# A three-attention decoder layer on one core: the last attention's maxima, its fillers and the end of the program in another order

## The chip, the cores and the metric

The kernel runs on one core of one Trainium2 chip. The metric is the device time of one execution in microseconds (us). A core has a matrix engine (PE, with PEld for its weight loads), VectorE (DVE), ScalarE (ACT), GpSimd (POOL) and SyncE (SP, whose queue issues the DMAs here). Each engine runs its own list of instructions in order, and they meet through semaphores only.

## What the reference computes

A decoder layer on 16 sequences of 256 tokens with 256 features: three attentions, each added to its input and normalised.

```python
x = _layernorm(x + attn1(x))             # 16 heads of 16; causal window of 128 and a prefix of 16 keys
x = _layernorm(x + attn2(x, ctx_1024))   # one head of 256 over the context, causal
x = _layernorm(x + ffn(x))               # below
# ffn: tokens in 4 blocks of 64; block e keeps 256 / 2**e features of its norm;
#      q, k, v from them, softmax attention with 8 heads of 32 over all 256 tokens,
#      an output product over 256 / 2**e features, bo, and x again
```

## The kernel before

One sequence is one unit of work, and the work on it is cut into four stages that lie on successive steps of one software pipeline: P (projections of attention 1 and their split in three bf16 parts), A (attention 1, one step later), B (attention 2, two steps later; with C1, the projections of attention 3) and C (the rest of attention 3, three steps later). Step t runs P of sequence t, A of t-1, B and C1 of t-2 and C of t-3, interleaved by hand on every engine. There are 19 steps: 0 to 3 are written out, 4 to 13 are a loop of two steps a round, 14 to 18 are written out. Steps 3 to 15 hold all stages; step 16 has no P, step 17 ("second last", called draining) B, C1 and C, step 18 ("last") C alone. The order on each engine is the order of the code in its `run(t, odd)`.

Names that the change and the prediction touch:

- PE: `A2_scores` (L931, L923, L926) writes attention 1's scores for their row maxima; `V2_projection` (L870, misc<-W2v,CT); `Pq`, `Pk` (L864, acc<-XT,W, four matmuls each) and `Pv` (L870, misc<-W,XT, in quarters); `C2_first` (L953) and `C2_last` (L963) write attention 3's scores for their maxima; `S2` (L995 to L1002) the scores of attention 2, `turn_P2` (L1019) turns its probabilities, `Y2_product` (L1028 to L1030) is its cross product; `turn_max` (L972) and `turn_max3` (L981) turn the maxima of attentions 1 and 3 into rows; `C3_scores(t, k)` (L1044, L1047) writes attention 3's transposed scores for key half k, `C3_products` (L1071) their products; `scores` (L1096 to L1104) and `products` (L1124, L1129) do the same for attention 1; `Z` (L878, misc<-CST,Z) turns B's second norm for C1; `keep_busy` (L939) issues matmuls whose result nobody reads.
- DVE: `rest1_of` (L724) is the subtraction that makes the second bf16 part, i = 0 for queries and 1 for keys. `maxima3_first` (L671), `maxima3_last` (L677) and `split_max3` (L683, L685) are attention 3's maxima, L798 to L804 those of attention 2; `copy_max3` (L690) and `copy_max` (L695) copy the turned rows, `spread_max` (L701) spreads them; L820 to L652 are Y2 and its norm's moments; `divide3` (L749, L752).
- ACT: `high_part` (L510), `mid_part` (L490), exponentials of attention 2 (L553), of attention 3 (L570, L573) and of attention 1 (L584, twelve a step), `copy_V1` (L519), L531 the evacuation V_plain of attention 3's values; `norm_end(2, Y2, Z2, ...)` (L497, Z<-Y) gives Z.
- POOL: `low_part` (L426), the roots of the norms (L433, L437), and after them `select` (L413, L418), which masks attention 1's exponentials, in this order.
- SP: the parts go out to DRAM as six copies a step (`bounce_out`, L343) and come back as the stacked queries Q1 and keys K1 (L350). SP takes them in order: three for the queries, the stack of queries, three for the keys, the next inputs, the stack of keys. `A2_scores` of the next step waits for both stacks.

Of the kernel before, what the change touches and what calls it, by code (L numbers as in the profile page):

```python
# [77 lines left out]
def build(nc, xT, x, ctxT, consts, w1_qkvT, w1_oT, w2_q, w2_k, w2_vT, b2, bv2, w3_qT, w3_kT, w3_vT,  # L78
          w3_oT, b3, bv3, bo3, out):
    with ExitStack() as ctx:  # L80
# [168 lines left out]
        def draining(t):  # L249

            return fixed(t) and t - LAG["A"] >= NB

# [232 lines left out]
        def _(act):  # L485
# [37 lines left out]
            def run(t, odd):  # L523
# [23 lines left out]
                if on("P", t):  # L547
                    high_part(t, 0, "Pq")
                    mid_part(rest1, parts1, evac1, N_EV1 * t + 1, mid1, 0)
# [14 lines left out]
                if on("P", t):  # L564
                    mid_part(rest1, parts1, evac1, N_EV1 * t + 2, mid1, 1)
                for k in range(2):
# [8 lines left out]
                    if on("P", t) and k == 0:  # L575
                        copy_V1(t, odd)
                    if on("B", t) and k == 1:
                        norm_end(2, Y2, Z2, b, z2_ready, root=1)
                for j in range(N_T1):
# [31 lines left out]
        def _(dve):  # L611
# [150 lines left out]

            def run(t, odd):
# [25 lines left out]
                if on("A", t):  # L789
                    split_max(nmax1, nmaxp1, H1, max1, N_SC1 * a + N_SC1, msplit1, 2 * a)  # L790
                if on("P", t) and not early(t):
                    rest1_of(t, 0, "Pq")
                if on("C", t):
                    maxima3_first(c, (0, 1))
                if on("B", t):
                    dve.wait_ge(proj2, 4 * b + 4)
                    for q, (lo, hi) in enumerate(((0, 128), (128, 384))):
                        nc.vector.tensor_reduce(nmax2[:, q:q + 1], bank_of("S2")[:, lo:hi], AX.X, ALU.max,  # L798
                                                negate=True).then_inc(max2, 1)
                    dve.wait_ge(max2, 4 * b + 2)  # L800
                    dve.wait_ge(rows2, 3 * b + 3)
                    nc.vector.tensor_tensor(nmaxr2[:], nmax2[:], row2[:], ALU.subtract).then_inc(max2, 1)
                    dve.wait_ge(max2, 4 * b + 3)
                    nc.vector.scalar_tensor_tensor(out=bias2[:], in0=nmaxr2[:], scalar=1.0 / 16.0, in1=row2_16[:],  # L804
                                                   op0=ALU.mult, op1=ALU.add).then_inc(max2, 1)
                if on("C", t):
                    maxima3_first(c, (2, 3))
                    maxima3_last(c)
                    split_max3(c)
                if on("A", t):  # L810
                    copy_max(mrow1, "mT1", mrows1, a + 1, mcopy1)
                if on("C", t):
                    copy_max3(c)
# [578 lines left out]
```

## Time and profile before

| | |
|---|---|
| median of 3 runs | 701.69 us (701.48 to 705.61) |
| the profiled execution | 703.16 us, span 701.4 us |
| granted TensorE clock, mean over the span | 0.983 of full speed |
| busy: PE, DVE, ACT, POOL | 648.3, 495.2, 351.1, 279.0 us |
| one step in the middle of the program | 39.9 us (mean of two) |

Rows of a timeline give the start in us from the span's start, the duration, engine, source line, operation, out<-in with shapes, and in brackets the idle time of the engine just before with what ended it. Rows that follow each other with one form are merged ("x4"); starts show spacing, since matmuls overlap and their ends are modelled. The chain of waits is the work that ended last, followed back: start, duration, engine, output and line. The clock is full at 2.4 GHz (1.00) or half (0.50, 1.2 GHz).

### The profile page before, as it was taken

What the parts mean: (1) busy time and instruction counts of PE and PEld (TensorE: products, weight loads), DVE (VectorE), ACT (ScalarE), POOL (GpSimd) and SP (SyncE); (2) the same over time, 40 slices, a digit from 0 to 9 for tenths busy, and PEclk for the clock granted to TensorE, in tenths of its full rate; (3) what the DMA queues carried; (4) which work ended last, traced back from release to release, by engine and by line L of the source; (5) the groups of instructions that cost most, each with busy time, mean ns of one, the idle gap of its engine ahead of it and who ended that gap; (6) DMA issues with size and microseconds to landing.
All of it is one profiled execution on the core that took longest, in us unless ns stands there. A gap on an engine that the chain in (4) does not pass through costs nothing.

```text
span 701.4 us, 17895 instructions
## 1 busy us (share of the span) xinstructions
PE 648.3 (92%) x6118; PEld 466.7 (67%) x6138; DVE 495.2 (71%) x1820; ACT 351.1 (50%) x788; POOL 279.0 (40%) x492
## 2 busy tenths in 40 slices
PE   7888899999999999999999999999999999979875
PEld 5546667767767777667767776677776776656553
DVE  4657386868678687778778777778878686856352
ACT  2134546464555646465464646465464646435331
POOL 3133445344234445334334544434344534414320
PEclk9899999999999999999999999999999999999998
DMA  8843325160613325070513426061432516000000
GB/s 276 227 150 101 111 67 161 48 195 30 194 50 105 105 78 162 31 209 30 170 56 93 131 72 168 31 199 41 133 93 73 155 45 182 32 17 16 1 16 16
DMA packets 46893, 71.38 MB, mean 102 GB/s; under 512 B 3760, under 2 KB 39280, under 8 KB 43760
## 3 DMA queue, kind: packets, MB, share of 16 engines
q1 hardware_dynamic: 46832, 70.67, 34.2%
q8 instruction: 26, 0.43, 0.2%
q14 instruction: 35, 0.29, 0.1%
HBM read 41.30 MB, written 29.36 MB: 101 GB/s over the span
## 4 chain that ended last, share of the span: by engine, by line
PE 59%; DVE 19%; issue 9%; ACT 7%; POOL 3%; DVEq 1%; ACTq 0%; POOLq 0%
PE misc L864 6%; PE acc L864 6%; PE acc L1124 4%; PE misc L870 4%; PE row_ps L931 4%; PE col_ps L1096 3%; ACT PT L584 3%; PE misc L1148 3%; PE row_ps L864 2%; PE row_ps L953 2%; PE misc L1002 2%; DVE Q L701 2%; DVE nmax L671 2%; PE acc L1071 2%; POOL rstd L433 2%
## 5 line engine op out<-in xcount | busy, mean ns | idle before, releaser
L433 POOL TENSOR_TENSOR rstd<-vare,minus_half 128x2 f32<-128x2 f32 (+1 forms) x48 | 38.7, 806 | 199.0 <-DVE nmean L643 150.5
L716 DVE CUSTOM_DVE_ANT_0 unused<-row_ps,CST 128x256 f32<-128x256 f32 x256 | 92.6, 419 | 8.1 <-issue 7.8
L426 POOL TENSOR_TENSOR parts<-rest,parts 128x512 bf16<-128x512 f32 x32 | 42.2, 1319 | 135.3 <-ACT parts L490 135.3
L418 POOL TENSOR_SCALAR_AFFINE_SELECT PT<-PT 128x512 f32<-128x512 f32 x128 | 81.9, 640 | 0.0
L584 ACT ACTIVATE PT<-col_ps 128x512 f32<-128x512 f32 x128 | 69.7, 602 | 12.0 <-PE col_ps L1098 11.9
L749 DVE RECIPROCAL rsum<-acc 128x128 f32<-128x128 f32 (+1 forms) x64 | 36.9, 615 | 48.8 <-PE acc L1071 48.7
L864 PE MATMUL acc<-XT,W 128*128 128x256 f32 x256 | 68.9, 388 | 0.1
L706 DVE TENSOR_REDUCE nmax<-row_ps 128x4 f32<-128x512 f32 x64 | 43.3, 680 | 22.8 <-PE row_ps L926 22.7
L931 PE MATMUL row_ps<-K,Q 96*128 96x256 bf16 x256 | 49.7, 275 | 2.8 <-DVE nmax L716 2.2
L413 POOL TENSOR_TENSOR pool_fence<-minus_half 128x1 f32<-128x1 f32 x128 | 24.9, 194 | 68.5 <-ACT PT L584 67.7
L584 ACT ACTIVATE PT<-row_ps 128x512 f32<-128x512 f32 x64 | 38.4, 600 | 24.9 <-PE row_ps L1104 24.9
L864 PEld LDWEIGHTS acc<-XT,W 128*128 128x128 f32 x256 | 46.3, 194 | 6.7 <-DMA W<-in_w_qkvT 1.0
L1096 PE MATMUL col_ps<-Q,K 128*128 128x256 bf16 x256 | 47.8, 279 | 2.1 <-DVE Q L701 0.4
L870 PE MATMUL misc<-W2v,CT 128*128 128x256 f32 x128 | 39.6, 395 | 4.1 <-ACT V_plain L531 2.0
L724 DVE TENSOR_TENSOR rest<-acc,parts 128x512 f32<-128x512 f32 x32 | 22.0, 687 | 27.3 <-ACT parts L510 20.3
L1124 PE MATMUL acc<-PT,V 128*32 128x256 f32 x512 | 41.0, 392 | 0.0
L570 ACT ACTIVATE PT<-col_ps 128x320 f32<-128x320 f32 x64 | 22.8, 408 | 34.7 <-PE col_ps L1047 34.7
L497 ACT ACTIVATE X<-Y,shift,rstd 128x256 f32<-128x256 f32 x32 | 17.5, 593 | 42.2 <-POOL shift L437 42.2
L631 DVE BATCH_NORM_STATS2 stats<-Y 128x6 f32<-128x256 f32 x96 | 36.1, 418 | 1.6
L1071 PE MATMUL acc<-PT,V 128*32 128x64 f32 (+3 forms) x512 | 37.2, 274 | 0.0
L931 PEld LDWEIGHTS row_ps<-K,Q 96*128 96x128 bf16 x256 | 21.0, 98 | 24.3 <-DVE nmax L716 13.7
L490 ACT ACTIVATE parts<-rest 128x512 bf16<-128x512 f32 x32 | 20.1, 629 | 32.7 <-DVE rest L724 32.7
(167 smaller groups left out, 1704.2 us busy)
## 6 DMA issues: line engine op xcount, KB each, us to landing
stacks_dram<-parts SPq DMA_DIRECT2D x32, 384.0 KB, 4.0
Q<-stacks_dram SPq DMA_DIRECT2D x16, 768.0 KB, 5.6
K<-stacks_dram SPq DMA_DIRECT2D x16, 768.0 KB, 6.0
stacks_dram<-parts SPq DMA_DIRECT2D x32, 256.0 KB, 3.5
XT<-in_xT SPq DMA_DIRECT2D x16, 256.0 KB, 3.4
stacks_dram<-parts SPq DMA_DIRECT2D x32, 128.0 KB, 2.5
XR<-in_x SPq DMA_DIRECT2D x16, 256.0 KB, 2.7
CT<-in_ctxT SPq DMA_DIRECT2D x16, 256.0 KB, 3.2
```

The lines of the kernel that those rows point to most:

```text
L418: nc.gpsimd.affine_select(p, p, [[0, 4], [1, P]], ALU.is_ge, fill_zero, base=0, channel_multiplier=-1).then_inc(select1, 1)
L426: nc.gpsimd.tensor_tensor(parts[:, i, 2, :, :].rearrange("p m t -> p (m t)"), rest[:, i, :], parts[:, i, 1, :, :].rearrange("p m t -> p (m ...
L433: nc.gpsimd.tensor_tensor(rstd[:, i:i + norms, :], vare[:, i:i + norms, :], minus_half[:, 0:2 * norms].rearrange("p (n q) -> p n q", q=2), ...
L584: nc.scalar.activation(PT1[:, j // 3, j % 3, :], BANKS[COL_BANKS1[j % 3]], ACT.Exp, scale=0.25).then_inc(exp1, 1)
L706: nc.vector.tensor_reduce(dst, row_ps[:, (j + 1) % 2, :].rearrange("p (h k) -> p h k", h=heads), AX.X, ALU.max, negate=True).then_inc(done, 1)
L716: last = nc.vector.tensor_tensor_reduce(unused[:, h, :], row_ps[:, (j + 1) % 2, u * S:u * S + S], mask_last[:], -1.0, 3.0e38, ALU.add, ALU ...
L864: return mm(bank_of(fill)[:, m * S:m * S + n], w[:, k, m * P:m * P + P], xt[:, k, 0:n], start=(k == 0), stop=(k == 1), skip_group_check=True)
L870: last = mm(bank_of(fill)[:, q * D:q * D + D], xt[:, k, q * P:q * P + P], w[:, k, 0:D], start=(k == 0), stop=(k == 1))
L931: last = mm(bank[:, u * S:u * S + S], q1[0:MROW, h, P:S], k1[0:MROW, h, :], start=True, stop=True)
L1071: last = mm(acc[32 * u:32 * u + 32, half, i, 0:n], w, PT3[:, k, u, col:col + n], start=(k == 0 and i == 0), stop=(k == 1), skip_group_chec ...
L1096: mm(bank[:, u * S:u * S + S], k1[:, h, 0:P], q1[:, h, :], start=(u == 0), stop=False, skip_group_check=True)
L1124: mm(bank[32 * u:32 * u + 32, :], v1[:, 0, 4 * g + u, :], p[:, u // 2, (u % 2) * S:(u % 2) * S + S], start=even, stop=False, skip_group_ch ...
```

## The change

- PE: `Pq(0)` moves from place 6 to place 2 among attention 1's scores, and `V2_projection` from places 2 to 5 to places 3 to 6. `C2_first` comes after one matmul pair of `Pk` in place of two; `C2_last` comes ahead of `Pk(2)` and `Pk(3)`. `Pv(2)` and `Pv(3)` come ahead of `C3_scores(t, 0)`, and `Y2_product` between the two `C3_scores`, save in the draining steps. `Z` moves behind `scores(1, 1)`, in step 2 behind `scores(2, 2)`.
- DVE: attention 3's maxima all come ahead of `rest1_of(t, 0)`, attention 2's maxima between `maxima3_first(c, (2, 3))` and `maxima3_last`, `copy_max3` ahead of `copy_max`.
- ACT: both `mid_part` come later, the first after PT2 and the second among attention 3's exponentials. Z's norm is issued after two of attention 1's exponentials, in step 2 after seven.
- Last step: PE no longer waits for `v3_plain` ahead of its fillers; these write bank m0 in place of m1, and three of them come ahead of `C2_last`.

No operation of the computation is added or removed; the last step has three more matmuls of `keep_busy`.

PE, step 3, from the end of attention 3's scores to its transposed scores (W,XT is `Pv` on L870 and `Pk` on L864; CST,P is `turn_P2`; the two rows with nmaxp are the turned maxima; V,PT is `Y2_product`; col_ps<-Q,K opens `C3_scores`). Before:

```order
L864 MATMUL acc<-XT,W 128x256 x2
L963 MATMUL row_ps<-K,Q 128x256 x2
L870 MATMUL misc<-W,XT 128x256 x2
L1019 MATMUL misc<-CST,P 128x128 x3
L972 MATMUL row_ps<-identb,nmaxp 32x128 x2
L981 MATMUL row_ps<-identb,nmaxp 128x128 x2
L1028 MATMUL misc<-V,PT 128x256
L1029 MATMUL misc<-V,PT 128x256
L1030 MATMUL misc<-V,PT 128x256
L1044 MATMUL col_ps<-Q,K 128x256
```

After (line numbers are 11 higher):

```order
L974 MATMUL row_ps<-K,Q 128x256 x2
L875 MATMUL acc<-XT,W 128x256 x2
L881 MATMUL misc<-W,XT 128x256 x2
L1030 MATMUL misc<-CST,P 128x128 x3
L983 MATMUL row_ps<-identb,nmaxp 32x128 x2
L992 MATMUL row_ps<-identb,nmaxp 128x128 x2
L881 MATMUL misc<-W,XT 128x256 x2
L1055 MATMUL col_ps<-Q,K 128x256
```

`C2_last` now stands ahead of the last two of `Pk`, two quarters of `Pv` stand where the three rows of `Y2_product` stood, and those three stand behind the ten rows of `C3_scores(t, 0)`.

ACT, step 3, from attention 2's turned probabilities to attention 1's first exponentials (L510 is `high_part`, L490 `mid_part`, L570 and L573 attention 3's exponentials, L519 `copy_V1`, Z the norm, L584 attention 1's exponentials). Before:

```order
L561 ACTIVATE PT<-misc 128x384
L490 ACTIVATE parts<-rest 128x512
L570 ACTIVATE PT<-col_ps 128x320
L570 ACTIVATE PT<-col_ps 128x256
L573 ACTIVATE PT<-row_ps 128x2x192
L519 ACTIVATE V<-misc 128x32x16
L570 ACTIVATE PT<-col_ps 128x320
L570 ACTIVATE PT<-col_ps 128x256
L573 ACTIVATE PT<-row_ps 128x2x192
L497 ACTIVATE Z<-Y,shift,rstd 128x256 x2
L584 ACTIVATE PT<-col_ps 128x512 x2
```

After (line numbers are 3 or 4 higher):

```order
L564 ACTIVATE PT<-misc 128x384
L494 ACTIVATE parts<-rest 128x512
L573 ACTIVATE PT<-col_ps 128x320
L573 ACTIVATE PT<-col_ps 128x256
L576 ACTIVATE PT<-row_ps 128x2x192
L494 ACTIVATE parts<-rest 128x512
L523 ACTIVATE V<-misc 128x32x16
L573 ACTIVATE PT<-col_ps 128x320
L573 ACTIVATE PT<-col_ps 128x256
L576 ACTIVATE PT<-row_ps 128x2x192
L588 ACTIVATE PT<-col_ps 128x512 x2
L501 ACTIVATE Z<-Y,shift,rstd 128x256 x2
```

The first `mid_part`, which stood ahead of attention 2's exponentials, now stands behind PT, the second behind three exponentials, and Z behind the first two exponentials of attention 1.

The diff, with pure shifts of lines left out. First the helper that names step 2, and ACT:

```diff
+        def first_Z(t):
+
+            return fixed(t) and t == LAG["B"]
...
                 if on("P", t):
                     high_part(t, 0, "Pq")
-                    mid_part(rest1, parts1, evac1, N_EV1 * t + 1, mid1, 0)
...
                 if on("P", t):
-                    mid_part(rest1, parts1, evac1, N_EV1 * t + 2, mid1, 1)
+                    mid_part(rest1, parts1, evac1, N_EV1 * t + 1, mid1, 0)
                 for k in range(2):
...
                     if on("P", t) and k == 0:
+                        mid_part(rest1, parts1, evac1, N_EV1 * t + 2, mid1, 1)
                         copy_V1(t, odd)
-                    if on("B", t) and k == 1:
+                for j in range(N_T1):
+                    if on("B", t) and j == (7 if first_Z(t) else 2):
                         norm_end(2, Y2, Z2, b, z2_ready, root=1)
-                for j in range(N_T1):
```

DVE, where `maxima2(b)` holds the removed block of attention 2's maxima (L796 to L805) unchanged:

```diff
+            def maxima2(b):
+                dve.wait_ge(proj2, 4 * b + 4)
...
+                if on("C", t):
+                    maxima3_first(c, (0, 1))
+                if on("B", t) and draining(t):
+                    maxima2(b)
+                if on("C", t):
+                    maxima3_first(c, (2, 3))
+                if on("B", t) and not draining(t):
+                    maxima2(b)
+                if on("C", t):
+                    maxima3_last(c)
+                    split_max3(c)
                 if on("P", t) and not early(t):
                     rest1_of(t, 0, "Pq")
                 if on("C", t):
-                    maxima3_first(c, (0, 1))
-                if on("B", t):
-                    dve.wait_ge(proj2, 4 * b + 4)
...
-                if on("C", t):
-                    maxima3_first(c, (2, 3))
-                    maxima3_last(c)
-                    split_max3(c)
+                    copy_max3(c)
                 if on("A", t):
                     copy_max(mrow1, "mT1", mrows1, a + 1, mcopy1)
-                if on("C", t):
-                    copy_max3(c)
```

PE:

```diff
-                    if 2 <= j <= 5 and on("B", t):
-                        V2_projection(t, j - 2)
-                    if j == 6:
+                    if j == 2:
                         Pq(0)
+                    if 3 <= j <= 6 and on("B", t):
+                        V2_projection(t, j - 3)
...
                 Pk(0)
+                if on("C", t):
+                    C2_first(t)
                 Pk(1)
-                if on("C", t):
-                    C2_first(t)
                 if on("C", t) and last_one:
                     C1_v(t)
                 if on("B", t):
                     S2(t)
+                if last_one:
+                    pe.wait_ge(ln3, N_LN3 * (NB - 2) + 4)
+                    keep_busy(3, "m0")
+                if on("C", t):
+                    C2_last(t)
                 Pk(2)
                 Pk(3)
-                if on("C", t):
-                    C2_last(t)
-                if last_one:
-                    pe.wait_ge(v3_plain, NB)
...
                 if last_one:
-                    keep_busy(5, "m1")
+                    keep_busy(5, "m0")
                 if on("C", t):
                     turn_max3(t)
-                if on("B", t):
+                Pv(2)
+                Pv(3)
+                if last_one:
+                    keep_busy(2, "m0")
+                if on("B", t) and draining(t):
+                    Y2_product(t)
+                if on("C", t):
+                    C3_scores(t, 0)
+                if on("B", t) and not draining(t):
                     Y2_product(t)
                 if last_one:
-                    keep_busy(2, "m1")
-                if on("C", t):
-                    C3_scores(t, 0)
-                Pv(2)
-                Pv(3)
-                if last_one or second_last:
+                    keep_busy(3, "m0")
+                if second_last:
                     keep_busy(3, "m1")
...
-                if on("C1", t) and not draining(t):
-                    Z(t)
...
                 scores(1, 1)
+                if on("C1", t) and not draining(t) and not first_Z(t):
+                    Z(t)
...
                 scores(2, 2)
+                if on("C1", t) and first_Z(t):
+                    Z(t)
...
                 if last_one:
-                    keep_busy(10, "m1")
+                    keep_busy(10, "m0")
```

## Rows read from the trace of the kernel before

**Rows 1.** Part 1 of the page: busy us, share, instructions.

```profile
PE 648.3 (92%) x6118; PEld 466.7 (67%) x6138; DVE 495.2 (71%) x1820; ACT 351.1 (50%) x788; POOL 279.0 (40%) x492
```

**Rows 2.** Chain of waits, one loop step: start, us, engine, output, line.

```profile
302.59 0.60 DVE nmax L677
303.73 0.30 PE row_ps L981 x2
...
310.92 0.59 ACT Z L497
```

**Rows 3.** Timeline of PE, the same step and the next one's first scores.

```profile
297.44 0.48 PE L953 MATMUL row_ps<-K,Q 32*128 32x256 f32 x2
...
302.61 0.49 PE L1019 MATMUL misc<-CST,P 128*128 128x128 f32 x3
303.24 0.28 PE L972 MATMUL row_ps<-identb,nmaxp 128*32 128x128 bf16 x2
...
303.85 0.65 PE L1028 MATMUL misc<-V,PT 128*128 128x256 f32 x2
...
305.30 0.48 PE L1044 MATMUL col_ps<-Q,K 32*128 32x256 f32 x2
...
306.23 1.13 PE L870 MATMUL misc<-W,XT 128*128 128x256 f32 x4
307.49 0.48 PE L1044 MATMUL col_ps<-Q,K 32*128 32x256 f32 x2
...
323.97 0.39 PE L926 MATMUL row_ps<-K,Q 96*128 96x128 bf16 x4
```

**Rows 4.** Timeline of ACT, the same step.

```profile
298.77 0.63 ACT L490 ACTIVATE parts<-rest 128x512 bf16<-128x512 f32 x1 [0.76 <-DVE rest L724]
...
303.14 0.49 ACT L561 ACTIVATE PT<-misc 128x384 f32<-128x384 f32 x1 [0.34 <-PE misc L1019]
...
310.42 1.09 ACT L497 ACTIVATE Z<-Y,shift,rstd 128x256 f32<-128x256 f32 x2 [0.79 <-POOL shift L437]
311.42 1.06 ACT L584 ACTIVATE PT<-col_ps 128x512 f32<-128x512 f32 x2
```

**Rows 5.** Timeline of DVE, the same step, attention 2's maxima.

```profile
300.26 0.62 DVE L798 TENSOR_REDUCE nmax<-misc 128x1 f32<-128x128 f32 x2 [0.33 <-PE misc L1002]
```

**Rows 6.** Timelines of PE and DVE in step 16, which has no P.

```profile
615.65 0.48 PE L953 MATMUL row_ps<-K,Q 32*128 32x256 f32 x2
...
616.79 1.29 DVE L671 TENSOR_REDUCE nmax<-row_ps 128x2 f32<-128x512 f32 x2 [0.79 <-PE col_ps L953]
```

**Rows 7.** Groups of instructions, PE's V2 projection: shapes, busy, mean ns, idle before, enders.

```profile
L870 PE MATMUL misc<-W2v,CT 128*128 128x256 f32 x128 | 39.6, 395 | 4.1 <-ACT V_plain L531 2.0 <-issue 1.9
```

**Rows 8.** Stacks: SP's timeline, landing times of L350, busy by stretch (DMA share, GB/s last).

```profile
302.37 0.33 SPq L350 DMA_DIRECT2D Q<-stacks_dram  x1
...
309.98 0.33 SPq L350 DMA_DIRECT2D K<-stacks_dram  x1
...
DMA to landing us min/median/max: 5.2/5.8/8.7
...
307.00:309.00 2.00, 1.87 (x45) 1.39 (x45) 1.89 (x10) 1.50 (x5) 0.21 (x1) 1.00 0.97 336
```

**Rows 9.** Timelines of POOL and PE in step 2, which has no C.

```profile
71.42 0.20 POOL L437 TENSOR_TENSOR shift<-rstd,nmean 128x4 f32<-128x4 f32 x1
...
73.94 0.64 POOL L418 TENSOR_SCALAR_AFFINE_SELECT PT<-PT 128x512 f32<-128x512 f32 x1
...
76.44 0.72 PE L1124 MATMUL acc<-PT,V 128*32 128x256 f32 x8
```

**Rows 10.** Timelines of DVE and PE in the last step.

```profile
680.64 0.23 DVE L685 TENSOR_TENSOR nmaxp<-nmax,nmaxp 128x64 bf16<-128x64 f32 x1
...
681.42 1.91 PE L939 MATMUL misc<-idle_work 128*128 128x512 bf16 x4 [2.08 <-ACT V_plain L531]
683.13 0.42 PE L981 MATMUL row_ps<-identb,nmaxp 128*128 128x128 bf16 x2
```

More of the change, by code:

```diff
@@ L761, in norm_XN @@
                                             ALU.mult, ALU.add).then_inc(xn_ready, 1)
+            def maxima2(b):
+                dve.wait_ge(proj2, 4 * b + 4)
+                for q, (lo, hi) in enumerate(((0, 128), (128, 384))):
+                    nc.vector.tensor_reduce(nmax2[:, q:q + 1], bank_of("S2")[:, lo:hi], AX.X, ALU.max,
+                                            negate=True).then_inc(max2, 1)
+                dve.wait_ge(max2, 4 * b + 2)
+                dve.wait_ge(rows2, 3 * b + 3)
+                nc.vector.tensor_tensor(nmaxr2[:], nmax2[:], row2[:], ALU.subtract).then_inc(max2, 1)
+                dve.wait_ge(max2, 4 * b + 3)
+                nc.vector.scalar_tensor_tensor(out=bias2[:], in0=nmaxr2[:], scalar=1.0 / 16.0, in1=row2_16[:],
+                                               op0=ALU.mult, op1=ALU.add).then_inc(max2, 1)
             def run(t, odd):
@@ L793, in run @@
                 if on("C", t):
-                    maxima3_first(c, (0, 1))
-                if on("B", t):
-                    dve.wait_ge(proj2, 4 * b + 4)
[L797 to L805, printed above, removed]
-                if on("C", t):
-                    maxima3_first(c, (2, 3))
-                    maxima3_last(c)
-                    split_max3(c)
+                    copy_max3(c)
                 if on("A", t):
                     copy_max(mrow1, "mT1", mrows1, a + 1, mcopy1)
-                if on("C", t):
-                    copy_max3(c)
                 if on("P", t) and not early(t):
@@ L1241, in run @@
                 Pk(0)
-                Pk(1)
                 if on("C", t):
                     C2_first(t)
+                Pk(1)
                 if on("C", t) and last_one:
```

## The prediction

> **What bounds the kernel now.** I read the page's busy shares first, then the chain of waits over the loop steps, then the timelines of PE, ACT, DVE and SP of one loop step, last those of steps 2, 16 and 18. PE is busy for 92% of the span [rows 1], but that counts overlapped tails. The chain shows what a step waits for outside PE: DVE's maxima of attention 3 end at 303.19 (302.59 and 0.60), PE turns them, and the norm of Y2 goes over POOL's root to ACT's Z at 310.92 [rows 2]. The timeline of PE has its idle time in one place, between 302.61 and 307.49 [rows 3]. The three transposes of turn_P2 start at 302.61 and the next instruction at 303.24, 0.63 later, though their row ends after 0.49 and holds a modelled tail of some 0.15: 0.3 is the wait for attention 3's last maxima, whose bank the turned maxima reuse. From there to 303.73 are 0.49 for two short transposes whose row is 0.28 with its tail: about 0.37 of waiting for the split maxima. The four matmuls of Pv at 306.23 need about 0.97 (their row of 1.13 less the tail) and the next scores come 1.26 later: 0.29 of waiting for attention 3's exponentials. Together 0.96 us. On ACT the matching place is the idle 0.79 ahead of Z, with twelve exponentials queued behind Z that do not need it [rows 4].
>
> **The step, part by part.** C2_last moves ahead of two matmul pairs of Pk, and DVE no longer puts the 0.7 us subtraction ahead of the maxima, so attention 3's maxima end about 1.2 us earlier. The two waits in front of the turned maxima, 0.67 us, go. What is late next? C2_first starts one pair, 0.43, earlier: 297.01 in place of 297.44 [rows 3]. Step 16 shows how soon DVE can follow: 1.14 us after the start of C2_first [rows 6], so at 298.15. Four reductions, two of which take 1.29 with 0.08 of overlap [rows 6], end at 300.6. Only then come attention 2's maxima, which began at 300.26 [rows 5]: 0.3 late. The row of turn_P2 shows no wait today [rows 3]; taking its slack as 0.2, the new order costs 0.1 of new waiting. Behind it on PE stand the turned maxima, on ACT the high part of the keys; both wait 0.1 longer.
>
> Then Pv's last quarters (about 0.97) cover DVE's copy of the turned maxima, C3_scores(0) follows, and Y2_product, 1.45 long (303.85 to 305.30 [rows 3]), covers the exponentials that C3_scores(1) waits for, about 1.1 us after their scores. That removes the 0.29. PE's net: 0.96 less 0.1, so 0.86. Y2_product itself ends within 0.1 us of where it ended, so Z is ready at about 310.4 as before. Here ACT's new order counts: with PE 0.86 earlier, attention 1's first two exponentials are ready from about 309.2 and fill the idle 0.79 and the 0.5 before it; what follows Z starts with the third one at 311.42 [rows 4], and two exponentials at 0.48 spacing are 0.96. PE says 0.86, ACT 0.96; I take 0.9. The rest of the step (products, attention 3's division, C4, the divisions of attention 1) hangs on these and shifts whole. Steps 3 to 16 are 14: 12.6 us. Bounds: 0 if both new orders find other waits, 1.2 if the new wait does not show and ACT's later waits go too.
>
> The subtraction of the queries starts about 4.6 us later, mid_part behind PT2 at about 303.7 rather than 298.77 [rows 4]: this is the price side, hidden by the stacks' slack. The stack of queries was issued 3.6 us after mid_part's start (298.77 to 302.37 [rows 4, 8]); it goes to about 307.3. SP has the three copies of the keys behind it, 768 KB behind 768 KB. At about 300 GB/s (336 in the busiest stretch [rows 8]) the two need 5.1 us, with start and landing about 7.5; the stack of keys is issued at about 315 in place of 309.98 and lands at the usual 5.8 by 321. The next step's first scores stood at 323.97 [rows 3], now at 323.1. So 2 us of slack remain of 8: cost nothing, and without that cover every us of lateness costs a us a step. POOL's two low parts, later too, still end before its next root is due for Z.
>
> The Trainium skill (DMA: Bandwidth & Descriptors, Queues, rings and completion order) says that each DMA engine takes an issuer's descriptors in ring order, which speaks against this change: the keys' copies cannot pass the stack of queries. The rows only show that both share one queue, not the order in it; if they could pass, the stack of keys would land some 3 us sooner and the sum would stay the same. The 7.5 above already treats them as serial.
>
> V2_projection waits on V_plain, with Pq's first pair now in between (0.43, more than one such wait). All idle time ahead of that group is 4.1 us in the program [rows 7]. Some lies in step 17, where nothing comes in between, and where DVE's maxima are the later ones the wait costs nothing today. I take 2.4; bounds 0 and 4.1.
>
> Step 2 has no attention 3 to fill the wait. Z's data come at 71.62 [rows 9], and all exponentials queue behind it. Now seven go first; but POOL's masks stand behind the same root, so the first products can start after two masks (0.64 and a fence of some 0.15 each) at 73.2 rather than 76.44 [rows 9]: 3.2 sooner. Step 3's stacks, delayed as above, may take a us of it back. I take 2.2; bounds 0 and 3.2. In steps 0 and 1 only mid_part of the queries changes place with the keys' high part; I take nothing, bounds 0.7 either way.
>
> The last step: the split maxima are ready at 680.87, but PE waits for V_plain, starts fillers at 681.42 and turns the maxima at 683.13 [rows 10]. Without that wait the turn is at 680.95: 2.2 us. Everything after it in the step is one chain, so all of it counts. Fillers now come in the waits; if the clock is at half when the scores come, this loses up to 1 us. Bounds 1.2 and 2.7. Step 17 keeps its order: nothing.
>
> Sum: 12.6 + 2.4 + 2.2 + 2.2 = 19.4. The profiled execution, 703.16 (span 701.4 and 1.8 around it), becomes 683.8; it lay 1.5 above the median of 701.69, from which the forecast is 682.3.
>
> **Rivals.** (1) Attention 2 becomes the late one. Its maxima now queue behind four reductions; for it speaks that DVE is already 0.3 late by my own sum, against it the slack in front of turn_P2. If DVE comes 0.45 later still, Y2, its norm and Z slide with it, and the step keeps 0.45: 14 times 0.45 is 6.3 less, 688.6. (2) The step's gain is given back at the next step's start, for instance by DVE, which runs its maxima back to back there. For it speaks that DVE starts a step with twelve maxima in a row, which PE follows bank by bank; against it that DVE's own work there hangs on attention 1's last products, which come earlier too. Then only the two ends and nothing of the rest is left: 701.7 - 4.4 = 697.3. (3) Slower: the stacks come late. Place: SP's queue from the stack of queries on. If both stacks need the longest landing time, 8.7 in place of 5.8 [rows 8], the keys land 5.8 later, at 326.8, 2.8 after the 323.97 at which the scores start today; 14 times 2.8 is 39, less 4.4 at the ends: 736. It decides from a landing later than 323.1 on, and makes the kernel slower from about 324.3. For it speaks the burst: nearly all copies of a step now lie in 15 us. Against it, that the median is 5.8 and today's slack 8 us.
>
> **How the numbers follow.** Chances: the forecast 0.72, (1) 0.16, (2) 0.07, (3) 0.05. The forecast's own bounds are 676 (1.2 a step and the better ends) and about 688; with (1) the range reaches to 693, where the step keeps 0.15. A difference of about 1%, 7 us, is what a measurement of this kernel can tell. Below 694.7 lie the forecast, (1) and a part of (2): 0.89. Within 1%: the rest of (2) and a mild form of (3): 0.07. Slower: 0.04.
>
> **What would show it.** Right: steps of about 38.9 us (39.9 now), the turned maxima directly behind turn_P2, no wait ahead of the second C3_scores, ACT without idle time ahead of Z, the turn of the last step 0.1 after its split. Wrong: PE waiting at turn_P2 for more than 0.4, ACT still idle ahead of Z, or the first scores of a step waiting for a DMA.

## The result, and the profile after

The changed kernel takes 685.68 us (median of 4 runs, 685.32 to 687.64) beside 703.55 for the kernel before (median of 4): a ratio of 0.976, 95% interval 0.9731 to 0.9788. Forecast were 682.3 from 701.69, a gain of 19.4 in the profiled execution; that execution went from 703.16 to 685.32, 17.84 less. The page's busy shares answer to [rows 1]; below them stands the chain by engine, after and then before:

```profile
PE 647.6 (95%) x6141; PEld 462.9 (68%) x6141; DVE 500.3 (73%) x1820; ACT 348.1 (51%) x788; POOL 275.4 (40%) x492
...
PE 76%; DVE 11%; issue 5%; ACT 3%; DMA 2%; POOL 2%; SPq 0%; DVEq 0%; ACTq 0%; POOLq 0%
...
PE 59%; DVE 19%; issue 9%; ACT 7%; POOL 3%; DVEq 1%; ACTq 0%; POOLq 0%
```

The chain that ends last now lies on PE for three quarters of the span, before for 59%. In [rows 2] a step went over DVE's maxima, Y2's norm, POOL's root and ACT's Z; now the chain of a step without the loop's jump consists of matmuls with 0.02 us of waiting. The timeline of PE after, the place of [rows 3] (PE's lines are higher by 11):

```profile
297.50 0.52 PE L1030 MATMUL misc<-CST,P 128*128 128x128 f32 x3
297.94 0.29 PE L983 MATMUL row_ps<-identb,nmaxp 128*32 128x128 bf16 x2
298.16 0.28 PE L992 MATMUL row_ps<-identb,nmaxp 128*128 128x128 bf16 x2
298.28 1.08 PE L881 MATMUL misc<-W,XT 128*128 128x256 f32 x4
299.30 0.48 PE L1055 MATMUL col_ps<-Q,K 32*128 32x256 f32 x2
...
300.23 0.70 PE L1039 MATMUL misc<-V,PT 128*128 128x256 f32 x2
...
301.72 0.48 PE L1055 MATMUL col_ps<-Q,K 32*128 32x256 f32 x2
```

From turn_P2 to the second C3_scores are 4.22 us, 4.88 before (302.61 to 307.49). The turned maxima follow turn_P2 directly, and no row shows idle time. The timeline of ACT, the place of [rows 4]:

```profile
304.39 1.09 ACT L588 ACTIVATE PT<-col_ps 128x512 f32<-128x512 f32 x2 [0.54 <-PE col_ps L1109]
305.61 1.09 ACT L501 ACTIVATE Z<-Y,shift,rstd 128x256 f32<-128x256 f32 x2
306.60 0.58 ACT L588 ACTIVATE PT<-row_ps 128x512 f32<-128x512 f32 x1
```

Two exponentials stand ahead of Z, whose idle 0.79 is gone. The V2 group of [rows 7], whose idle time was 4.1:

```profile
L881 PE MATMUL misc<-W2v,CT 128*128 128x256 f32 x128 | 38.5, 386 | 0.7 <-issue 0.7
```

SP's timeline answers to [rows 8]:

```profile
302.03 0.33 SPq L354 DMA_DIRECT2D Q<-stacks_dram  x1
...
309.85 0.33 SPq L354 DMA_DIRECT2D K<-stacks_dram  x1
```

And the view of the tile K, with who waited for it (us in total, times) and how long its DMAs took to land:

```profile
who waited for it (us, times):
...
  PE row_ps L934: 2.0, 1
...
DMA to landing us min/median/max: 5.4/5.6/8.3
```

The stack of keys is issued 12.35 us behind turn_P2 (some 12.5 in the forecast, 7.4 before). PE waited for a stack once in the whole program, 2.0 us, in step 1 (its first scores at 25.87; more on that below).

Where the 17.84 lie, from the starts of turn_P2 in each step (and of C4 in the last two):

| stretch | before | after | gain | forecast |
|---|---|---|---|---|
| start to turn_P2 of step 2 | 64.68 | 66.53 | -1.85 | 0 |
| step 2 to step 3 | 38.47 | 35.72 | 2.75 | 2.2 |
| step 3 to 17, ten steps without the jump | 39.37 (mean) | 38.30 (mean) | 10.68 | |
| the same, four steps with the jump back | 40.41 (mean) | 39.85 (mean) | 2.26 | |
| both, 14 steps | | | 12.94 | 12.6 + 2.4 |
| turn_P2 of step 17 to its C4 | 15.24 | 13.60 | 1.64 | 0 |
| C4 of step 17 to C4 of step 18 | 19.49 | 17.11 | 2.38 | 2.2 |

Each stretch runs from one turn_P2 to the next, and the 14 from step 3 to step 17 answer to the forecast's steps 3 to 16. C4 is the output product of attention 3 (L1157 before, L1168 after).

### The profile page after: what moved, and what is told of

The parts are those of the page before. It is cut to its first block, busy times and chain, and to the rows that moved or that the text cites. A ratio compares the mean times of both kernels' runs of the same rounds, so it can differ in the third digit from the quotient of the medians.

```text
span 683.6 us, 17921 instructions
## 1 busy us (share of the span) xinstructions
PE 647.6 (95%) x6141; PEld 462.9 (68%) x6141; DVE 500.3 (73%) x1820; ACT 348.1 (51%) x788; POOL 275.4 (40%) x492
## 4 chain that ended last, share of the span: by engine, by line
PE 76%; DVE 11%; issue 5%; ACT 3%; DMA 2%; POOL 2%; SPq 0%; DVEq 0%; ACTq 0%; POOLq 0%
PE acc L875 8%; PE misc L881 7%; PE misc L875 7%; PE col_ps L1107 4%; PE acc L1135 4%; PE acc L1082 4%; PE row_ps L942 4%; PE misc L1159 3%; PE row_ps L875 2%; PE col_ps L1055 2%; PE row_ps L964 2%; PE misc L889 2%; PE row_ps L1115 2%; PE misc L1013 2%; PE acc L1140 2%
## 5 line engine op out<-in xcount | busy, mean ns | idle before, releaser
L430 POOL TENSOR_TENSOR parts<-rest,parts 128x512 bf16<-128x512 f32 x32 | 38.0, 1192 | 154.2 <-ACT parts L494 154.2
L875 PE MATMUL acc<-XT,W 128*128 128x256 f32 x256 | 73.2, 395 | 0.1
L753 DVE RECIPROCAL rsum<-acc 128x128 f32<-128x128 f32 (+1 forms) x64 | 36.8, 615 | 31.3 <-PE acc L1082 31.2
L875 PEld LDWEIGHTS acc<-XT,W 128*128 128x128 f32 x256 | 43.4, 191 | 13.3 <-issue 8.6
L556 ACT ACTIVATE P<-misc,bias 128x128 f32<-128x128 f32 (+1 forms) x32 | 13.2, 417 | 57.0 <-DVE bias L777 57.0
L573 ACT ACTIVATE PT<-col_ps 128x320 f32<-128x320 f32 x64 | 22.8, 409 | 33.5 <-PE col_ps L1058 33.5
L675 DVE TENSOR_REDUCE nmax<-row_ps 128x2 f32<-128x512 f32 x32 | 20.6, 688 | 22.2 <-PE col_ps L964 22.2
```

Source lines behind the costliest of these rows:

```text
L430: nc.gpsimd.tensor_tensor(parts[:, i, 2, :, :].rearrange("p m t -> p (m t)"), rest[:, i, :], parts[:, i, 1, :, :].rearrange("p m t -> p (m ...
L875: return mm(bank_of(fill)[:, m * S:m * S + n], w[:, k, m * P:m * P + P], xt[:, k, 0:n], start=(k == 0), stop=(k == 1), skip_group_check=True)
```

## The experiments

Twelve kernels in three sets. Ratios are against the kernel before of the same set (medians 702.95, 702.76 and 701.23). "Steps" are turn_P2 to turn_P2 in the loop, without and with the jump back (before 39.42 and 40.41, the changed kernel 38.39 and 39.85). The sets ran on three chips, and the kernel before differs between them and the result by up to 2.3 us, so differences to the changed kernel's 685.68 are rough; the steps come from the profiles.

| run | median us | ratio, 95% interval | steps |
|---|---|---|---|
| z_undone | 698.84 | 0.9943, 0.9921 to 0.9966 | 39.35, 40.78 |
| fillers_undone | 695.00 | 0.9896, 0.986 to 0.9932 | 38.95, 40.31 |
| maxima_undone | 685.10 | 0.9751, 0.9708 to 0.9793 | 38.64, 40.14 |
| v2_undone | 690.19 | 0.9843, 0.9795 to 0.9891 | 38.89, 39.78 |
| z_alone | 700.17 | 0.9964, 0.9942 to 0.9987 | 39.36, 40.42 |
| fill_step1 | 686.17 | 0.975, 0.9717 to 0.9782 | 38.38, 39.85 |
| body_of_four | 684.64 | 0.9736, 0.9702 to 0.977 | 38.38, 40.92 |
| no_loop | 686.29 | 0.9763, 0.9725 to 0.9801 | 38.95, none |
| after_again | 683.33 | 0.975, 0.9722 to 0.9779 | 38.38, 39.75 |
| old_order_steps_0_to_2 | 682.60 | 0.9727, 0.9703 to 0.9751 | 38.38, 39.75 |
| no_loop_single_waits | 680.47 | 0.9696, 0.9664 to 0.9729 | 38.31, none |
| both_together | 676.84 | 0.9656, 0.9622 to 0.9689 | 38.31, none |

**One part undone at a time.** z_undone:

```diff
-                    if on("B", t) and j == (7 if first_Z(t) else 2):
+                    if on("B", t) and j == (7 if first_Z(t) else 0):
...
+                if on("C1", t) and not draining(t) and not first_Z(t):
+                    Z(t)
                 scores(1, 0)
                 scores(1, 1)
-                if on("C1", t) and not draining(t) and not first_Z(t):
-                    Z(t)
```

> The changed kernel with one part undone: attention 2's Z is written by ACT ahead of all twelve exponentials of attention 1 again and turned by PE right behind the third scores (step 2 keeps its new place for Z). Theory: PE is now the chain from turn_P2 to C4 without a wait, and an order of ACT counts only where it makes PE wait. Z comes 8.1 us after turn_P2, the first two exponentials then end 0.9 later, but PE has Z's transposes to do meanwhile; by the rows of the changed kernel scores(2,0) would start about 0.5 later: 14 steps times 0.5, 7 us (4 to 10) slower than the changed kernel, about 692.5, and PE's waits appear at the fifth to seventh scores. Rival, the forecast's own count: two exponentials, 0.96 a step, 13 us slower, 699. Rival: PE's waits ahead of C3 alone made the gain, 0 to 1 us slower, 686.

Measured: 13 us slower, 0.96 in a step without the jump: the rival, the forecast's own count of two exponentials, and not my later theory. Its timelines of ACT and PE, one step:

```profile
348.20 1.09 ACT L501 ACTIVATE Z<-Y,shift,rstd 128x256 f32<-128x256 f32 x2 [1.73 <-POOL shift L441]
...
348.44 0.40 PE L1115 MATMUL row_ps<-Q,K 128*128 128x128 bf16 x4
349.43 0.65 PE L889 MATMUL misc<-CST,Z 128*128 128x128 f32 x4 [0.59 <-ACT Z L501]
```

Z starts 8.08 behind turn_P2 (340.12), as in the changed kernel (8.11): its place on ACT does not make Z earlier. It decides what ACT does before: here it stands idle for 1.73, and its third exponential (350.15) begins 10.03 behind turn_P2, 9.10 in the changed kernel (306.60). PE, behind its third scores, waits 0.59 for Z. Both places of Z went back together here, so what each costs alone is not shown.

fillers_undone:

```diff
+                if on("B", t):
+                    Y2_product(t)
+                if on("C", t):
+                    C3_scores(t, 0)
                 Pv(2)
                 Pv(3)
...
-                if on("B", t) and draining(t):
-                    Y2_product(t)
-                if on("C", t):
-                    C3_scores(t, 0)
-                if on("B", t) and not draining(t):
-                    Y2_product(t)
```

> The changed kernel with one part undone: Y2_product stands ahead of C3_scores(0) again and Pv's last two quarters behind it. Theory: the wait of C3_scores(1) for attention 3's exponentials comes back, 0.20 a step by the rows of before (0.51 to the next instruction against 0.31 without a wait), and nothing else: 13 steps, 2.6 us (2 to 4) slower than the changed kernel, about 688.3. Rival: Y2_product 1.4 earlier brings Z forward by as much and gives that back, 0 or a gain: 685 to 686.

Measured: 9 us slower, 0.56 a step, more than twice the theory. (14 times 0.56 is 7.8; the end of the program, at a lower granted clock, adds to it: see the last section.) The timeline of PE in this version:

```profile
337.26 0.28 PE L992 MATMUL row_ps<-identb,nmaxp 128*128 128x128 bf16 x2
337.78 0.67 PE L1039 MATMUL misc<-V,PT 128*128 128x256 f32 x2 [0.24 <-ACT PT L564]
...
340.18 1.13 PE L881 MATMUL misc<-W,XT 128*128 128x256 f32 x4
341.44 0.48 PE L1055 MATMUL col_ps<-Q,K 32*128 32x256 f32 x2
```

There are two waits. The 0.2 of C3_scores came back as expected (1.26 from Pv at 340.18 to C3_scores, 1.02 in the changed kernel from 298.28). The other one is Y2_product's, for ACT's copy of attention 2's turned probabilities; the kernel before hid it behind the split maxima, and Pv's quarters hide it in the changed one.

maxima_undone (here DVE's part; C2_first, C2_last and the middle parts go back as well):

```diff
+                if on("P", t) and not early(t):
+                    rest1_of(t, 0, "Pq")
                 if on("C", t):
                     maxima3_first(c, (0, 1))
-                if on("B", t) and draining(t):
+                if on("B", t):
                     maxima2(b)
...
-                if on("P", t) and not early(t):
-                    rest1_of(t, 0, "Pq")
                 if on("C", t):
                     copy_max3(c)
```

> The changed kernel with one part undone: DVE subtracts the queries' rest ahead of attention 3's maxima again, attention 2's maxima stand between the two pairs of reductions, C2_first and C2_last stand where they stood in PE's order, and ACT's middle parts go out where they did. Theory: the two waits of PE in front of the turned maxima come back, 0.21 and 0.27 by the rows of before, and everything behind them moves with them: 14 times 0.48, 6.7 us (5 to 9) slower than the changed kernel, about 692.4. Rival: DVE's order only shifts a wait, ACT and PE make up for it by Z's new place: below 2 us, 687.

Measured: no slower that medians could tell, so in the time the rival came true, and the theory's 5 to 9 us did not. The rows show a loss and a gain inside. PE's timeline:

```profile
295.82 0.49 PE L1027 MATMUL misc<-CST,P 128*128 128x128 f32 x3
296.45 0.28 PE L980 MATMUL row_ps<-identb,nmaxp 128*32 128x128 bf16 x2
296.94 0.28 PE L989 MATMUL row_ps<-identb,nmaxp 128*128 128x128 bf16 x2 [0.21 <-DVE nmaxp L689]
...
298.08 0.48 PE L1052 MATMUL col_ps<-Q,K 32*128 32x256 f32 x2
```

Both waits are back, as the theory had it: 2.26 from turn_P2 to C3_scores, 1.80 in the changed kernel. By C4 0.39 of the 0.46 are left (13.21 against 12.82), and from C4 to the next turn_P2 this version is 0.14 faster (25.43 against 25.57). That is the price of the new order, but not a wait that PE's rows show: 0.06 lies ahead of turn_P2 (it starts 0.28 behind the start of Pv's last matmul, 0.22 here), the rest where C2_first now stands between two pairs of Pk (0.31 from one start to the next where the form changes, 0.22 where it does not). So the part in the change's name is worth 0.25 a loop step, 3.0 us over steps 3 to 16. The other side of the account is step 2 (34.64 against 35.72 to the next turn_P2), and the start, where this execution was 1.74 earlier.

v2_undone:

```diff
-                    if j == 2:
+                    if 2 <= j <= 5 and on("B", t):
+                        V2_projection(t, j - 2)
+                    if j == 6:
                         Pq(0)
-                    if 3 <= j <= 6 and on("B", t):
-                        V2_projection(t, j - 3)
```

> The changed kernel with one part undone: attention 2's value quarters start right behind the third scores again, with the first pair of the queries' projection behind them. Theory: the wait for V_plain comes back in the steps that do not begin with the loop's jump, 0.36 each in ten of them, and not in the four that begin with it, where PE waits for DVE's first maxima anyway: 3.6 us (3 to 4.5) slower than the changed kernel, about 689.3, with turn_P2 to turn_P2 38.75 and 39.8 in turn. Rival, the wait counts in every step: 5 us, 690.7, both kinds of steps longer. Rival: the first maxima of DVE hide it everywhere: 0.

Measured as the theory said, a little more: 0.50 in steps without the jump, nothing (-0.07) in those with it, 4.5 us in all by the medians. The wait, as PE's timeline has it:

```profile
321.59 0.67 PE L881 MATMUL misc<-W2v,CT 128*128 128x256 f32 x2 [0.34 <-ACT V_plain L535]
```

The 0.34 are idle time; the row's start is 0.50 later than it would be without the wait, since a matmul that does not wait starts while the one before it still runs.

**One part alone.** z_alone is the kernel before with both places of Z as in the change.

> The kernel before with one part of the change alone: Z's new places on ACT (behind two exponentials, in step 2 behind seven) and on PE. Undone one at a time, the parts cost 0.96 (Z), 0.56 (fillers), 0.25 (maxima) and 0.50 (values, every other step) a step, 2 in sum, where all four together gave 1.03. Theory: they hide one another, and a part alone gives less than its undoing costs: PE still waits 0.68 in front of the turned maxima and the second C3_scores, so Z alone can give at most 1.03 less 0.68, 0.35 a step, 5 us, and step 2 its 2.4: about 7 us faster than before, 695.5 (693 to 698). Rival, the parts add: 0.96 a step and 2.4, 16 us, 687. Rival, Z needs the earlier PE to be worth anything: 2.4 in step 2 alone, 700.5.

Measured: the third rival. The steps stay at 39.36 and 40.42, and what is gained, 2.6 us by the medians, is step 2's (35.12 to the next turn_P2, 38.47 before). What costs 0.96 a step to undo is worth nothing alone. The steps say why: z_alone keeps all of PE's waits and takes 39.36; z_undone has none of them but has the old Z, and takes 39.35. Two limits, PE's and ACT's, lay 0.01 us apart, 0.06 below the 39.42 of the kernel before, so neither side alone could gain more than that.

**The start.** fill_step1:

```diff
                             projection(i, first=True)
+                    keep_busy(8, "c1")
```

> The changed kernel with eight idle matmuls between the projections of step 1 and its first scores, where PE waited 2.04 us for the stack of keys and the granted clock was 0.5 from 28 to 40 us. Theory: the clock holds through the first scores, and the idle matmuls further on, which at half clock end after the data they cover, cover them again: 1 to 2 us faster than the changed kernel. Rival: DVE's twelve maxima set the pace there at either clock, and the clock falls behind the scores anyway: within 0.5 us of the changed kernel.

Measured: the rival, no difference. The clock did hold, 0.86 from 28 to 40 us in place of 0.50, and from the first scores to turn_P2 of step 2 it is 38.9 us (40.7, and 39.6 in after_again). But the eight matmuls took 1.7 us where PE otherwise waited 2.04 (0.46 in after_again), and the first scores came at 27.60 (25.87, and 24.61). So the run does not show that the clock is worth nothing there. The start differs from run to run: turn_P2 of step 2 stood between 63.1 and 66.5 in the twelve runs, and at 64.25 in after_again, the same kernel as the 66.53. The -1.85 of the table is not the change's.

**The jump.** The four steps that begin with it gained 0.56, the others 1.07. (Why they gained less is in the next section; here it is what the jump costs.) In the changed kernel DVE's first maxima behind the jump and PE's scores there, and below them the same maxima in a step without it:

```profile
280.87 0.69 DVE L710 TENSOR_REDUCE nmax<-row_ps 128x4 f32<-128x512 f32 x1 [2.63 <-PE row_ps L937]
...
281.62 0.39 PE L934 MATMUL row_ps<-mask_q,identb 128*128 128x512 bf16 x1 [0.17 <-DVE nmax L710]
...
283.66 0.39 PE L934 MATMUL row_ps<-mask_q,identb 128*128 128x512 bf16 x1 [0.94 <-DVE nmax L710]
...
318.62 0.69 DVE L710 TENSOR_REDUCE nmax<-row_ps 128x4 f32<-128x512 f32 x1 [0.55 <-PE row_ps L937]
```

DVE is idle 2.63 in place of 0.55, though PE's first scores were there 2 us earlier, and PE comes to stand behind it. body_of_four:

```diff
-            with eng.Fori(4, NB - 3, 2) as t:
+            with eng.Fori(4, NB - 5, 4) as t:
                 run(t, 0)
                 run(t + 1, 1)
-            for t in range(NB - 2, NB + LAG["C"]):
+                run(t + 2, 0)
+                run(t + 3, 1)
+            for t in range(NB - 4, NB + LAG["C"]):
```

> The changed kernel with four steps in the loop's body in place of two, steps 12 and 13 written out behind it. Theory: from turn_P2 to turn_P2 a step takes 38.39, or 39.82 with the jump back in it, because DVE stands idle 2.63 behind the jump and PE waits for its first maxima; three of the four jumps go, 3 times 1.43, 4.3 us faster than the changed kernel, about 681.4, and both kinds of steps stay as they are. Rival: the 1.43 belongs to every other step whether it jumps or not (the two sets of buffers differ): 0. Rival: the longer body costs as much in instruction loads as it saves in jumps: steps of 38.6 to 38.9 without a jump, as steps 3 and 14 take now, 1 to 2 us faster.

no_loop has `for t in range(NB + LAG["C"])` and nothing else.

> The changed kernel with all 19 steps written out, no loop. Theory: four jumps go, 4 times 1.43, 5.7 us faster than the changed kernel, about 680. Rival: straight code is slower than the second pass of a loop, as steps 3 and 14 (38.68 and 38.90) are against 38.39: ten steps of 38.7, so 4 us faster at best; if each step loads its code late, slower than the changed kernel.

Measured: steps inside the longer body are 38.38, so the 1.4 does belong to the jump; the one jump left cost 2.5 (40.92, one step in one profile). The written-out steps of both take 38.9 to 39.0, half a microsecond more than the loop's, and that ate the gain: by the medians body_of_four is 1.5 us below fill_step1 of the same set, which gained nothing on the changed kernel, and no_loop not at all. Why? Written-out code waited for every earlier use of a PSUM bank, the loop's body for the last one alone. no_loop_single_waits is no_loop with this besides:

```diff
-            if not fixed(t):
+            if not fixed(t) or 4 <= t < NB:
                 m = same[same.index(n) - 1]
```

> The changed kernel with all 19 steps written out, and in steps 4 to 15 PE waits for the last use of a PSUM bank alone, as the loop's body does, where written-out steps wait for every earlier use of it. Theory: these waits are what makes a written-out step 38.9 us long and the second step of the loop 38.4; with neither the jumps nor the waits twelve steps take 38.4 each: 6.5 us faster than the version with all steps written out, 5.5 faster than the changed kernel, about 680. Rival: a written-out step is slow because its instructions are fetched once each: steps stay at 38.9 and the time at 686.

Measured: 38.31 in every step; not the fetching of instructions but PE's waits made the written-out step 0.6 longer. The trace has 26 waits a step on PE's queue in place of 77 (the page's count, 16385 instructions against 17017, holds 20 matmul records besides that are missing from the trace); the idle time that they add on PE is put down to no other engine. A window of one such step is all PE (busy us first, granted clock 1.00):

```profile
331.00:370.00 39.00, 38.86 (x383) 28.68 (x383) 31.46 (x117) 22.18 (x53) 16.86 (x30) 1.00 0.37 109
```

**Step 2.** after_again and old_order_steps_0_to_2, whose DVE part is:

```diff
+                if on("P", t) and not on("C", t) and not early(t):
+                    rest1_of(t, 0, "Pq")
                 if on("B", t) and not draining(t):
                     maxima2(b)
```

> The changed kernel itself, once more, as the measure for the three runs beside it. Theory: its profile was a late start (first scores of step 1 at 25.87, turn_P2 of step 2 at 66.53, against 63.1 to 66.5 in the other runs) and the rest will repeat within 0.1 a step: steps of 38.4 and 39.8 in turn, median 685 to 687.

> The changed kernel, but steps 0 to 2, which have no attention 3, keep the old order of the queries' subtraction on DVE and of the two middle parts on ACT. Theory: in step 2 DVE's spread of the queries' maxima took 2.07 us beside POOL's low part (1.22 alone), and PE waited 0.86 for it; in the old order POOL's low part comes earlier and the spread takes 1.22 again: turn_P2 of step 2 to that of step 3 falls from 35.72 to about 34.7, 1 us faster than the changed kernel, all later steps as they are. Rival: the stacks of step 3 or the clock take it back: 0.

The timelines of POOL, DVE and PE in step 2 of the changed kernel:

```profile
68.18 3.26 POOL L430 TENSOR_TENSOR parts<-rest,parts 128x512 bf16<-128x512 f32 x2 [8.24 <-ACT parts L494]
...
68.35 2.07 DVE L705 COPY Q<-mrow 32x4096 bf16<-32x4096 bf16 x1
...
70.48 0.39 PE L1107 MATMUL col_ps<-Q,K 128*128 128x256 bf16 x2 [0.86 <-DVE Q L705]
```

And those of DVE and POOL with the old order there:

```profile
65.31 1.22 DVE L711 COPY Q<-mrow 32x4096 bf16<-32x4096 bf16 x1
...
66.02 1.53 POOL L430 TENSOR_TENSOR parts<-rest,parts 128x512 bf16<-128x512 f32 x1 [3.98 <-ACT parts L494]
```

DVE's copy takes 2.07 when it begins behind POOL's low parts, 1.22 when it begins first; then POOL's takes 1.53 (1.16 alone). In thirteen other steps of the changed kernel the copy begins behind one low part and takes 1.52 (1.22 in every step of the kernel before); PE does not wait for it there. By the profiles step 2 gives back 0.84 (34.87 against 35.71 in after_again); the medians, 682.60 and 683.33, cannot tell 0.7. The median of after_again lies below the 685 to 687 expected; the kernel before is faster in that set too (701.23 against 703.55). The Trainium skill (Advanced Engine Details and Errata, VectorE Performance Modes) says that VectorE's second port to SBUF is shared with GpSimd, so that GpSimd's instructions and VectorE's two-port ones block each other. The trace agrees in that each is longer beside the other; which mode the copy ran in, no run shows.

both_together joins the last two versions.

> All steps written out with single waits in steps 4 to 15, and the old order of the subtraction and the middle parts in steps 0 to 2. Theory: 1 us faster than the version with written-out steps and single waits, about 679, and faster than both kernels. Rival: no faster than that version.

Measured: 676.84, 3.6 below the version without the old order, more than the theory; by the turn_P2 of steps 2 and 16 the profiles differ by 1.6 (533.32 against 534.88), so part of the 3.6 is the runs'. Of the 1.6, 1.5 lie in step 2 (35.04 against 36.56), where the other version's step 3 waited for the stack of keys (next section). Its interval lies below that of the changed kernel in the same set (0.9622 to 0.9689, 0.9722 to 0.9779): it beats both kernels.

## Why the prediction was right

**Steps 3 to 16, 15.0 forecast (12.6 and V_plain's 2.4), 12.94 measured.** The sum holds, but by luck: two terms were wrong by as much, one each way. Measured by the starts of PE's rows, in a loop step without the jump, the waits were 0.18 ("0.3"), 0.27 ("about 0.37") and 0.20 ("0.29"), with 0.02 at attention 1's scores 0.67 together and not 0.96, because a short transpose or the next matmul starts 0.15 to 0.31 behind a row of another type even when nothing is late. The new order costs 0.15 ("0.1"). So "PE's net ... 0.86" is 0.52. V_plain's wait was worth 0.50 and not 0.17 a step, more than its idle time, by which the forecast had bounded it. The rows before, and after:

```profile
327.12 0.39 PE L926 MATMUL row_ps<-K,Q 96*128 96x128 bf16 x4
327.85 0.67 PE L870 MATMUL misc<-W2v,CT 128*128 128x256 f32 x2 [0.34 <-ACT V_plain L531]
...
322.27 0.39 PE L937 MATMUL row_ps<-K,Q 96*128 96x128 bf16 x4
322.50 0.65 PE L881 MATMUL misc<-W2v,CT 128*128 128x256 f32 x2
```

The second row of each pair starts 0.73 behind the first before, 0.23 after. Together that is 1.02, and the loop's steps without the jump gained 1.03. "ACT says 0.96" was borne out by z_undone (0.96); both engines had to give way, as the forecast said.

The step that failed is "the rest of the step hangs on these and shifts whole", with V_plain on top, in the four steps with the jump. There the waits gained 0.74 up to the first scores behind the jump, and V_plain nothing: PE waited for DVE's first maxima before the change too, in the row

```profile
288.93 0.39 PE L923 MATMUL row_ps<-mask_q,identb 128*128 128x512 bf16 x1 [0.70 <-DVE nmax L706]
```

and waits for them 0.94 after it. Behind that wait 0.5 to 1.0 of the lead is left, 0.71 on the mean, so DVE's restart gives back almost nothing of it; it only leaves V_plain's 0.5 a step, 2.0 in all, without effect. That is not rival (2), which would have cost the whole gain. The mean of the two kinds of steps came to 39.12, with 38.9 forecast.

**Attention 2's maxima.** The new wait at turn_P2, put at 0.1, shows as no idle time on PE; 0.06 is the most that lies there. Rival (1) wanted 0.45.

**The stacks.** In the changed kernel they are issued as forecast: with the usual 5.6 the stack of keys issued at 309.85 lands 2.5 ahead of the first scores at 317.97 (8.2 before, forecast 2), and no step of the loop waits. Rival (3) did not come true, but its place is where the slack ends. In five of the other kernels with the new order a later step waited for the stack of keys, for 0.24 to 0.92, the longest in step 3 of no_loop_single_waits:

```profile
83.58 0.39 PE L932 MATMUL row_ps<-K,Q 96*128 96x128 bf16 x4 [0.92 <-DMA K<-stacks_dram]
```

There the keys were issued 12.84 behind turn_P2, in the changed kernel 11.91, and the same step did not wait. Whoever shortens the step further has to look at this wait first.

**Step 2, 2.2 forecast, 2.75 measured** to the next turn_P2. Z's new place alone gave 3.35 (z_alone, 38.47 to 35.12); the rest of the change took 0.6 back. The forecast had 3.2 less 1 for the stacks; in this execution no stack was waited for, and it was DVE's copy. With the old order of the subtraction the gain would have been 3.6 (38.47 to 34.87). "POOL's two low parts, later too, still end before its next root" was true and not enough: the low parts slowed DVE's copy beside them, and the step lost 0.84. PE's wait for Z before, and its first products after, which do wait for a mask as forecast:

```profile
72.80 0.72 PE L878 MATMUL misc<-CST,Z 128*128 128x128 f32 x4 [3.55 <-ACT Z L497]
...
75.22 0.64 PE L1135 MATMUL acc<-PT,V 128*32 128x256 f32 x8 [1.08 <-POOL PT L422]
```

The products start 8.69 behind turn_P2, 11.76 before, 3.07 sooner where the forecast had 3.2. One part of it the forecast did not see: before, the products stood behind PE's own scores, which ran at a granted clock of 0.57 (73 to 77 us) after that wait; the changed kernel has 1.00 there (72 to 79).

**The last step, 2.2 forecast, 2.38 measured.** The split and the turn, after, the place of [rows 10]:

```profile
665.16 0.22 DVE L689 TENSOR_TENSOR nmaxp<-nmax,nmaxp 128x64 bf16<-128x64 f32 x1
...
665.53 0.27 PE L992 MATMUL row_ps<-identb,nmaxp 128*128 128x128 bf16 x2 [0.48 <-DVE nmaxp L689]
```

The turn comes 0.15 behind the split; the forecast said 0.1, and 2.2 before. By its distance from C4 of step 17 the turn gained 2.12 (7.32 in place of 9.44). The rest lies behind it, where the granted clock was 0.63 before (682 to 685) and 1.00 after. All kernels with the change's last step take 17.1 us for this stretch, before and z_alone 19.4 to 19.5.

**Steps 0, 1 and 17, nothing forecast.** The start's -1.85 is the execution's. Step 17's 1.64 is the clock's: its order is the same, and the window behind its turn_P2 has 1.00 after:

```profile
644.00:649.00 5.00, 3.46 (x37) 2.45 (x38) 2.92 (x9) 0.96 (x4) 0.00 (x0) 1.00 0.01 3
```

The same window before (658 to 663) had 0.73; Y2's three rows there took 1.02 to 1.06, and 0.59 to 0.67 after. It does not belong to the order: z_alone, whose step 17 has the order of before, took 13.60 as the changed kernel does, at a clock of 1.00 (657 to 662), and z_undone, with the order of after, took 15.23 at 0.69. Why the clock fell in those two executions stays open. The -1.85 and the 1.64, neither of them the change's, nearly cancel in the table's sum, which is luck again.

## What to carry to other kernels

Where two engines each hold a step to almost the same length, a part of a change is worth what its undoing costs only together with the rest: undo parts one at a time and also try one alone, and take the smaller of the two engines' gains for the whole. Count a wait by the starts of the rows, not by the idle time. Move work later only after looking what will then run beside it on another engine, and write straight code with as few waits as the loop it replaces.

## What was not expected of the hardware

- A jump back costs DVE about 2.1 us of idle time (2.63 against 0.55) with a body of two steps, 2.5 (3.08) with one of four. The Trainium skill (Runtime: NRT & Kernel Launch, Instruction fetch mechanics) says that a taken branch beyond the instructions already held waits for a fetch by DMA; the runs show the idle time and that it goes with the jump, not what fills it.
- 51 more waits a step on PE's queue (77 in place of 26, 612 over twelve steps), which the trace puts down to no engine that was late, make a step 0.64 us longer.
- From turn_P2 of step 16 to that of step 17, with the same work, took 36.7 us in the changed kernel both times and 36.8 to 41.2 in the other versions. The time goes with the granted clock in the first 12 us of the stretch: 0.86 where it took 36.7 and 36.8, 0.72 to 0.75 for 37.3 to 38.0, 0.57 and 0.58 for 39.6 to 39.8, 0.52 for 41.1 and 41.2 (fillers_undone, z_alone). Only the kernel before, with its own order, took 37.7 at 0.86. At the end of a program, where PE waits, some 4 us can lie in the clock of one execution.
